# Graph network with a GRU: product of the messages behind the scan, buffers three deep, fused PSUM reads

### Which function is being tuned?

```python
def _gru_cell(x, h, W_ih, b_ih, W_hh, b_hh):
    gi = x @ W_ih.T + b_ih
    gh = h @ W_hh.T + b_hh
    i_r, i_z, i_n = jnp.split(gi, 3, axis=-1)
    h_r, h_z, h_n = jnp.split(gh, 3, axis=-1)
    r = jax.nn.sigmoid(i_r + h_r)
    z = jax.nn.sigmoid(i_z + h_z)
    n = jnp.tanh(i_n + r * h_n)
    return (1.0 - z) * n + z * h

# x (100000, 64), src and dst (50000,) with dst sorted, edge_attr (50000, 32)
h = x
msg_base = jax.nn.relu(edge_attr @ W1.T + b1) @ W2.T + b2
for _ in range(4):
    msg = msg_base * h[dst]
    agg = jax.ops.segment_sum(msg, src, num_segments=100000)
    h = _gru_cell(agg, h, W_ih, b_ih, W_hh, b_hh)
return _layernorm(x + h, axis=-1)          # over 64 columns, eps 1e-5
```

### What does the change do?

The product of the next group's messages stands directly behind the scan of the odd tick. In the same loop, VectorE's part of the dense half moves one tick later (its difference, gate and sum belong to half `tick - 2`, its product with the reset gate to half `tick - 1`), ScalarE's dense tanh goes to the end of the tick, the bias matmuls of the slots to TensorE's end of the tick, and the buffers `hTb`, `Rb`, `Zb` grow from two to three and `xTb` from three to four. The PSUM banks become one tensor, so that ScalarE's sigmoid and VectorE's two operations on the slots read two banks in one instruction instead of two. Ahead of the loop, more stages of the edge network run inside the sort, and the stores of the gathered `x` and the row gathers have other places.

```diff
@@ -56,8 +56,9 @@
 DENSE = 9800
 NYB = 10
 NOL = 4
-ROW_AT = 38
-ROW_STEP = 51
+ROW_AT = 37
+ROW_STEP = 45
+XI_BEFORE = 35
 PAUSE = 8
 
 
@@ -230,10 +231,10 @@
         BW = 2 * P
         d_in = [carve(BW) for b in range(4)]
         x_in = [carve(BW) for b in range(4)]
-        hTb = [carve(BW) for b in range(2)]
-        xTb = [carve(BW) for b in range(3)]
-        Rb = [carve(BW) for b in range(2)]
-        Zb = [carve(BW) for b in range(2)]
+        hTb = [carve(BW) for b in range(3)]
+        xTb = [carve(BW) for b in range(4)]
+        Rb = [carve(BW) for b in range(3)]
+        Zb = [carve(BW) for b in range(3)]
         Db = [carve(BW) for b in range(3)]
         y_b = [carve(BW) for b in range(NYB)]
         sq_b = [carve(BW) for b in range(2)]
@@ -242,7 +243,9 @@
         sq_n = [carve(GW) for b in range(2)]
         sum_n = [carve(GT) for b in range(2)]
 
-        bank = [ctx.enter_context(nc.psum_tensor(f"bank{b}", [P, 4 * P], F32)) for b in range(8)]
+        psum = ctx.enter_context(nc.psum_tensor("psum", [P, 8 * 4 * P], F32))
+        bank = [psum[:, b * 4 * P:(b + 1) * 4 * P] for b in range(8)]
+        slot_gates = [psum[:, (1 + 2 * b) * 4 * P:(3 + 2 * b) * 4 * P].rearrange("p (u f) -> p u f", u=4) for b in range(2)]
 
         def v3(a, u):
             return a.rearrange("p (u f) -> p u f", u=u)
@@ -292,11 +295,10 @@
             res, lay, k, p = [], "T", 0, 0
             for L, m, ls in phases():
                 if L != lay:
-                    work = len(ls) * (2 if m >= 15 else 1)
-                    res.append((kk[k], 0 if m >= 15 else min(work // 4, 1)))
+                    res.append((kk[k], 0 if m >= 15 else (len(ls) + 1) // 4 if len(ls) > 3 else 0))
                     k ^= 1
                     if m >= 15:
-                        res.append((pp[p], work // 5))
+                        res.append((pp[p], (len(ls) + 1) // 2))
                         p ^= 1
                     lay = L
                 k ^= len(ls) & 1
@@ -307,7 +309,7 @@
             return res + [(kk[k], 0), (pp[p], 0)]
 
         TURNS = turn_list()
-        MLP_FIRST = 3
+        MLP_FIRST = 5
         MLP_SORT = MLP_FIRST + sum(w for _, w in TURNS)
         MLP_TILES = (TILES - 16) // (GROUPS + 1 - MLP_SORT)
 
@@ -385,7 +387,7 @@
                     load_attr(i + 3)
                 sp.wait_ge(S["base_copied"], i + 1)
                 sp.dma_start(rows_of(i)[:, :, 0:XROW], v3(base_st[i % 3], GT)).then_inc(S[f"base_stored{i % 3}"], 16)
-                while xi_at < (i - 10 if i < MLP_SORT else MLP_SORT - 10 + (i - MLP_SORT) // 2):
+                while xi_at < i // 2 - 1:
                     store_xi(xi_at)
                     xi_at += 1
 
@@ -404,6 +406,9 @@
 
             load_x(0)
             load_x(1)
+            while xi_at < XI_BEFORE:
+                store_xi(xi_at)
+                xi_at += 1
             for n in range(TICKS_A):
                 if n < NA and UA[n][0] == 1:
                     j = UA[n][1]
@@ -416,7 +421,7 @@
                     sp.wait_ge(S["xm_ready"], j + 1)
                     rows = xm[j * 1024:(j + 1) * 1024, :].rearrange("(p u) f -> p (u f)", u=GT)
                     sp.dma_start(rows, xm_st[j % 2]).then_inc(S[f"xm_stored{j % 2}"], 16)
-                if n >= 2 and xi_at < GROUPS:
+                if n % 5 in (0, 2) and xi_at < GROUPS:
                     store_xi(xi_at)
                     xi_at += 1
                 if 4 <= n < NA + 4:
@@ -504,10 +509,10 @@
                     load_mask(k // 2 + 1)
                 if tick + 3 < HALVES:
                     load_dense(tick + 3)
-                if 3 <= tick < B_TILES + 3:
-                    store_dense(tick - 3)
-                if tick >= B_TILES + 12 and tick % 4 == 0:
-                    for m in range(tick - 12, tick - 8):
+                if 4 <= tick < B_TILES + 4:
+                    store_dense(tick - 4)
+                if tick >= B_TILES + 13 and (tick - 13) % 4 == 0:
+                    for m in range(tick - 13, tick - 9):
                         if m < HALVES:
                             store_dense(m)
 
@@ -734,17 +739,18 @@
                     mm = nc.tensor.transpose(bank[0][:, u * P:(u + 1) * P], xc[G % 3][:, (4 * b + u) * P:(4 * b + u + 1) * P], ident[:, :])
                 mm.then_inc(S["xt_ready"], 1)
 
-            def gates_s(k):
-                first = 1 + k % 2 * 2
+            def bias_s(k):
                 if k >= 2:
                     pe.wait_ge(S["rz_ready"], k - 1)
                     pe.wait_ge(S["s_pre"], k - 1)
                 for h in range(2):
-                    nc.tensor.matmul(bank[first + h][:, :], ones_bf[:, :], bias_rows[:, :], start=True, stop=False, skip_group_check=True)
+                    nc.tensor.matmul(bank[1 + k % 2 * 2 + h], ones_bf[:, :], bias_rows[:, :], start=True, stop=False, skip_group_check=True)
+
+            def gates_s(k):
                 pe.wait_ge(S["scanned"], k + 1)
                 pe.wait_ge(S["h_copied"], k + 1)
                 for u in range(4):
-                    mm = nc.tensor.matmul(bank[first + u // 2][:, u % 2 * 4 * HID:(u % 2 + 1) * 4 * HID], X[k % 2][:, u * P:(u + 1) * P],
+                    mm = nc.tensor.matmul(slot_gates[k % 2][:, u, :], X[k % 2][:, u * P:(u + 1) * P],
                                           gate_w[:, :], start=False, stop=(u == 3), skip_group_check=True)
                 mm.then_inc(S["sg_ready"], 1)
 
@@ -761,27 +767,27 @@
                 if m >= 1:
                     pe.wait_ge(S["b_z"], m)
                 for g in range(2):
-                    mm = nc.tensor.matmul(bank[5][:, g * BW:(g + 1) * BW], gate_pair[:, g * P:(g + 1) * P], hTb[m % 2], start=True, stop=True)
+                    mm = nc.tensor.matmul(bank[5][:, g * BW:(g + 1) * BW], gate_pair[:, g * P:(g + 1) * P], hTb[m % 3], start=True, stop=True)
                 mm.then_inc(S["b_grz"], 1)
                 if m >= 1:
                     pe.wait_ge(S["b_pre"], m)
                 if m >= B_TILES:
                     for a in range(2):
                         nc.tensor.transpose(bank[6][:, (2 + a) * P:(3 + a) * P], x_in[m % 4][:, a * P:(a + 1) * P], ident[:, :])
-                nc.tensor.matmul(bank[6][:, 0:BW], gate_pair[:, 2 * P:3 * P], hTb[m % 2], start=True, stop=True).then_inc(S["b_gn"], 1)
+                nc.tensor.matmul(bank[6][:, 0:BW], gate_pair[:, 2 * P:3 * P], hTb[m % 3], start=True, stop=True).then_inc(S["b_gn"], 1)
 
             def back_b(m):
                 pe.wait_ge(S["b_h"], m + 1)
                 if m >= 1:
                     pe.wait_ge(S["b_rows"], m)
-                pe.wait_ge(S["b_turn_copied"], min(m + 3, HALVES))
+                pe.wait_ge(S["b_turn_copied"], min(m + 4, HALVES))
                 for a in range(2):
                     cols = slice(a * P, (a + 1) * P)
                     if m < B_TILES:
                         mm = nc.tensor.transpose(bank[7][:, cols], Db[m % 3][:, cols], ident[:, :])
                     else:
                         nc.tensor.matmul(bank[7][:, cols], Db[m % 3][:, cols], center_pair[:, :], start=True, stop=False)
-                        mm = nc.tensor.matmul(bank[7][:, cols], xTb[m % 3][:, cols], center_pair[:, :], start=False, stop=True)
+                        mm = nc.tensor.matmul(bank[7][:, cols], xTb[m % 4][:, cols], center_pair[:, :], start=False, stop=True)
                 mm.then_inc(S["b_back"], 1)
 
             turn_b(0)
@@ -793,10 +799,12 @@
                     gates_s(last)
                 if tick < HALVES:
                     gates_b(tick)
-                if 2 <= tick < HALVES + 2:
-                    back_b(tick - 2)
+                if 3 <= tick < HALVES + 3:
+                    back_b(tick - 3)
                 if tick + 1 < HALVES:
                     turn_b(tick + 1)
+                if k is not None:
+                    bias_s(k)
 
         @block.scalar
         def _(act):
@@ -893,10 +901,7 @@
                 act.wait_ge(S["sg_ready"], k + 1)
                 if k >= 2:
                     act.wait_ge(S["s_h"], k - 1)
-                for h in range(2):
-                    rz = v3(RZs[k % 2], 4)[:, 2 * h:2 * h + 2, :]
-                    ins = nc.scalar.activation(rz, v3(bank[1 + k % 2 * 2 + h][:, :], 2)[:, :, 0:2 * HID], ACT.Sigmoid)
-                ins.then_inc(S["rz_ready"], 1)
+                nc.scalar.activation(v3(RZs[k % 2], 4), slot_gates[k % 2][:, :, 0:2 * HID], ACT.Sigmoid).then_inc(S["rz_ready"], 1)
 
             def tanh_s(k):
                 act.wait_ge(S["s_pre"], k + 1)
@@ -905,23 +910,23 @@
 
             def copy_turn_b(m):
                 act.wait_ge(S["b_turned"], m + 1)
-                if m >= 2:
-                    act.wait_ge(S["b_diff"], m - 1)
-                nc.scalar.copy(hTb[m % 2], bank[7][:, BW:2 * BW]).then_inc(S["b_turn_copied"], 1)
+                if m >= 3:
+                    act.wait_ge(S["b_diff"], m - 2)
```

(85 more changed lines are left out.)

### Where does the old version spend its time?

One profiled execution on the slowest core, in us unless ns is written; L12 is line 12 of the kernel. 1 busy time (PEld: TensorE's weight loads), 2 busy tenths in 40 slices (PEclk: granted clock), 3 DMA queues, 4 the chain that ended last, 5 costly groups with the idle time before them and its releaser, 6 DMA issues. The chain is left out here.

```text
span 4337.3 us, 58430 instructions
## 1 busy us (share of the span) xinstructions
PE 3073.0 (71%) x14599; PEld 2181.6 (50%) x14759; DVE 3378.2 (78%) x9218; ACT 2210.6 (51%) x5245; POOL 2973.1 (69%) x2757
## 2 busy tenths in 40 slices
PE   4579799999978878788888888888878887600000
PEld 2333344444446666666666667776767776500000
DVE  7888777777768888878878889999989998799600
ACT  1111278888866555656656666666666665311000
POOL 7777525666648777767777577766476776477777
PEclk9589899999989999999999999999999999855555
DMA  3766596777756565645555455556554444222100
GB/s 68 92 79 89 88 201 199 202 211 205 201 146 143 133 136 127 138 122 135 133 132 132 126 142 145 140 139 143 128 128 119 120 118 109 67 62 62 43 20 19
DMA packets 693015, 535.98 MB, mean 124 GB/s; under 512 B 432080, under 2 KB 563419, under 8 KB 692685
## 3 DMA queue, kind: packets, MB, share of 16 engines
q1 hardware_dynamic: 604877, 431.59, 39.6%
q0 software_dynamic: 87808, 100.64, 12.8%
HBM read 315.80 MB, written 218.81 MB: 123 GB/s over the span
## 5 line engine op out<-in xcount | busy, mean ns | idle before, releaser
L546 POOL DMA_INDIRECT early<-table,src_row x1176 | 1342.5, 1142 | 579.8 <-issue 363.1
L747 PE MATMUL bank<-gate_w,early 128*128 128x256 f32 x3136 | 785.6, 396 | 0.0
L747 PEld LDWEIGHTS bank<-gate_w,early 128*128 128x128 f32 x3136 | 628.4, 200 | 133.9 <-issue 8.0
L546 POOL DMA_INDIRECT early<-edge_rows,edge_idx x392 | 371.2, 947 | 332.5 <-issue 210.0
L1290 DVE TENSOR_TENSOR_SCAN early<-early,bank 64x512 f32<-64x512 f32 x392 | 497.2, 1268 | 110.7 <-PE bank L734 79.2
L546 POOL DMA_INDIRECT early<-xm,src_node x392 | 467.5, 1192 | 155.1 <-issue 119.2
L699 PE MATMUL bank<-dense,gate_pair 128*128 128x512 f32 x1176 | 544.6, 600 | 7.1 <-DVE dense L1242 5.4
L734 PE MATMUL bank<-ident,early 128*128 128x128 f32 x1568 | 254.6, 288 | 379.7 <-issue 342.9
L605 POOL DMA_INDIRECT out_dram<-msgb,rep_idx x392 | 399.6, 1019 | 170.8 <-issue 126.8
L764 PE MATMUL bank<-dense,gate_pair 128*128 128x256 f32 x1568 | 430.3, 398 | 90.5 <-ACT dense L910 88.5
L546 POOL DMA_INDIRECT msgb<-x_dram,early x392 | 387.7, 989 | 119.3 <-issue 119.3
(11 more groups left out here) (183 smaller groups left out, 6764.7 us busy)
## 6 DMA issues: line engine op xcount, KB each, us to landing
early<-run_mask SPq DMA_DIRECT2D x196, 256.0 KB
dense<-table SPq DMA_DIRECT2D x390, 128.0 KB
table<-dense SPq DMA_DIRECT2D x194, 256.0 KB, 2.3
table<-early SPq DMA_DIRECT2D x147, 256.0 KB, 2.1
early<-table SPq DMA_DIRECT2D x147, 256.0 KB, 4.3
xm<-dense SPq DMA_DIRECT2D x98, 260.0 KB, 4.1
table<-dense SPq DMA_DIRECT2D x195, 128.0 KB
dense<-x_dram SPq DMA_DIRECT2D x195, 128.0 KB
```

The lines of the kernel that those rows point to most:

```text
L546: pool.indirect_dma_start(out=o, out_offset=None, in_=rows, in_offset=bass.IndirectOffsetOnAxis(ap=idx, axis=0)).then_inc(s, 16)
L747: mm = nc.tensor.matmul(bank[first + u // 2][:, u % 2 * 4 * HID:(u % 2 + 1) * 4 * HID], X[k % 2][:, u * P:(u + 1) * P], gate_w[:, :], star ...
```

### What were the times without the change?

| | before |
|---|---|
| time, median of 3 | 4339.68 us |
| profiled execution | 4339.06 us, span 4337.3 us |
| TensorE matmul busy | 3073.0 us (71%) |
| VectorE busy | 3378.2 us (78%) |
| ScalarE busy | 2210.6 us (51%) |
| GpSimd busy | 2973.1 us (69%) |
| mean granted clock of TensorE | 0.892 |

### Did it help?

The kernel now needs 5.1% less time.

The kernel after takes 4115.77 us (median of four, 4107.13 to 4123.57) against 4338.96 us (4335.79 to 4341.48): a ratio of 0.9485, 95% interval 0.9465 to 0.9506. That is 223 us less, where 80 us less were forecast; the range of 4205 to 4315 us doesn't hold it. The profiled execution has a span of 4121.5 us against 4337.3 us.

The account below looks back on a forecast made before the run. GpSimd's gathers were taken to bound the first two steps, VectorE the last two. 4340 us less 75 us in the last two steps and 8 us ahead of the loop gave 4257 us, stated as 4260 us, range 4205 to 4315 us.

Parts of the forecast that it names:

- the direction: Whole kernel: faster with chance 0.84, the same 0.08, slower 0.08.
- what bounds each half: Tick loop: GpSimd's gathers bound the first two steps, VectorE the last two, busy 364 of 400 us there.
- the step from the first bound to "no change": First two steps: the diff takes no gather away, so they should stay as they are, at no gain.
- The first part: First two steps: GpSimd does nothing but gather, 1.49 us with its gap, eight per group, 5.97 us per tick.
- The second part: First two steps: with no gather taken away, the ticks should keep their length.
- The last two steps: VectorE's two waits, for tanh and transposes, go away: net 0.4 us x 190 ticks = 75 us.
- the fused operations: VectorE's fused pairs in the last two steps: may save 0.05 us more per tick.
- The new wait of the slots' difference for its tanh: VectorE's tick, last two steps: the difference, now before the scan, waits some 0.2 us for a later tanh.
- the gathers' own pace: Last two steps: gathers alone would need 5.7 us per tick, below the expected tick of about 6.1 us.
- Ahead of the loop: 17 more small matrix stages run inside the sort, VectorE's 26 us idle time shrinks: about 8 us net.
- behind it: After the loop: the final scatter is untouched.
- The way to the other side: TensorE's third gate matmul waits for the dense product; 0.5 us more per tick ends near 4440 us; slower has chance 0.08.

### Why was the prediction wrong?

The forecast was 4260 us; the kernel took 4115.77 us, 223 us less than before. In the traces 92 us of the gain lie in the first two of the four steps, 101 us in the last two, 13 us in the gaps between steps and 9 us ahead of the loop. So the gain has two causes of about the same size: in the first two steps each gather became shorter (1.054 instead of 1.185 us), and in the last two VectorE's waits and work per tick fell by 0.52 us. The forecast had the direction, and it had what bounds each half: GpSimd's gathers the first two steps, VectorE the last two. What failed was the step from the first bound to "no change", which put the gain of the first two steps at nothing; it hid 92 us.

**The cause that was missed: the gathers themselves became shorter.** The forecast said: in the first two steps GpSimd gathers without a pause, 1.49 us with its gap, eight per group, and as the change takes no gather away, these steps stay as they are. The first part holds. With one of the eight gathers of each group left out, and all other work kept, the kernel before took 5.43 us per tick in these steps instead of 5.89 us, and 6.42 us in the last two steps as ever, so gathers set that pace and only that one. The second part took the mean duration of a gather for a property of the gather. It is one of VectorE's order. Before, five products, differences and sums with both inputs in SBUF ran back to back in each tick, and the gathers that started among them took up to 2.2 us where a free one takes 0.94 us; 206 of 206 gathers over 1.75 us ended 0.82 us behind the last of the five. The change puts an operation on PSUM between them and one of the five ahead of the scan. The mean gather of the first two steps fell from 1.185 to 1.054 us, which is 4 x 0.131 = 0.52 us per tick, and the tick fell from 5.89 to 5.41 us: 92 us between the scans of the two steps. With the run of five put back into the kernel after and all else kept, the mean gather was 1.138 us, GpSimd again never waited for VectorE in these steps, the ticks took 5.83 us, and the kernel 4287.71 us. That is 172 us over the kernel after, of which about half lies in its last two steps, where VectorE's dense difference and its scan wait 52 us each again. TensorE's clock does not explain the first two steps: it was granted 0.942 there before, 0.973 after and 0.996 with the run of five put back, where the ticks were longer than with 0.973. In the kernel before, with the same operations in an order of dependent pairs, which puts gaps of 0.035 us into the run, the mean gather was 0.982 us.

The Trainium skill, "SBUF — State Buffer", section "SBUF: two separate sides", says that a VectorE instruction with two SBUF inputs and a GpSimd instruction that reads SBUF contend for one pair of ports, that whichever starts first holds it for its whole instruction, and that the other is blocked. The trace agrees in part. In the program a gather reads its column of row numbers from SBUF, and the 44 gathers of the kernel before that start during the first of the five instructions all end 0.82 us behind the end of that one. But the 306 that start during the second to fourth all end 0.82 us behind the fifth: they are held for the rest of the run, not for one instruction of 0.41 us. That a pair of ports is what they wait for, no run here shows; the runs show the times.

**The last two steps, right but too small.** The forecast gave them 75 us: VectorE is their bound, its waits of the dense difference for the tanh and of the scan for the transposes go away, and a tick falls by 0.4 us. They gave 101 us, 0.52 us per tick. In these two steps the first wait fell from 54.0 to 9.8 us and the second from 36.0 to 0.8 us, together 0.41 us per tick. VectorE's idle time per tick fell from 0.72 to 0.30 us, and its busy time by 0.10 us instead of the 0.05 us allowed for the fused operations; with these alone split again, one for each PSUM bank, the ticks took 0.10 us more. The new wait of the slots' difference for its tanh, put at 0.2 us per tick, was 12.1 us in 196 ticks, 0.06 us. The forecast also set the gathers' own pace there at 5.7 us; its terms, 1.15 us and 0.30 us, give 5.8 us, which changes nothing, as it was not reached before. The waits that went away depend on where the dense product with the reset gate stands: with it moved behind the two sums alone the last two steps took 6.09 us per tick instead of 5.90 us, and the kernel 4179.26 us.

**Ahead of the loop, near, but not firmly; behind it, right.** The first scan came 8.8 us earlier (forecast 8 us), and VectorE's idle time between 200 and 400 us shrank from 26.2 to 15.6 us. The closeness is partly luck: with the same code ahead of the loop the first scan came at 1273.4 to 1279.2 us in three traces with the old code and at 1270.4 to 1274.7 us in five with the new, 4.0 us apart in the mean. The final scatter took 527.3 us before and 527.2 us after. The three gaps between the steps gave 12.6 us that the forecast had not counted.

**The way to the other side did not come.** It was that TensorE's third gate matmul would wait for the dense product and pass that on to the next scan. TensorE does wait there (the matmul 128.4 us in the first two steps, and in the last two the transposes just ahead of it 51.2 us), but its transposes for the scan come in time: the scan waits 24.3 us for them in the whole loop, 79.2 us before. Put behind the sums, the same product does cost 63 us, so the chain is real and the new place is early enough.

**The product of the messages behind the scan,** which names the change, is a small part: with it back at the end of the tick the kernel took 4150.12 us, 34 us of the 223 us, and the first two steps took 5.38 us per tick, as short as the 5.41 us of the kernel after.

**Where the gathers start matters too.** With the dense product moved behind the two sums, four operations on SBUF alone follow each other, and yet the mean gather of the first two steps stayed at 1.05 us. In the ticks whose run is these four alone, 56 gathers of these steps start during the first of the four and are let go at its end, and only 4 during the second or third. In the last two steps 79 start during the second or third, all are held to the end of the fourth, and the mean rises from 1.02 to 1.10 us; there the gathers are not the bound.

What stays open: why a gather that comes during the first operation of a run gets in and a later one does not; where the product of the messages stands directly ahead of the run, the picture is less clean. And which of the regrouped waits gives how much of the last two steps was not taken apart further than the moves above: the deeper buffers, ScalarE's tanh at the end of the tick and the early bias matmuls were not tried alone.

### What carries over to other kernels?

Where GpSimd's gathers are the bound, ask what their duration depends on before taking it as given: sort them by their start within the tick, and if many end at the same moment, look at what VectorE was doing until shortly before. Then break VectorE's runs of operations with two SBUF inputs by putting work on PSUM, which has to be done anyway, between them. Look also at where in the run the gathers start, as a run that few of them meet costs little. A dependent operation directly behind its source also breaks a run, but costs VectorE time: in the kernel before it made the gathers shortest of all (0.98 us) and the kernel 65 us slower.

### What did the runs show of the hardware?

- A gather of 128 rows takes 0.94 us of GpSimd and up to 2.2 us beside VectorE. In the kernel before, all 206 gathers over 1.75 us end 0.82 us behind the last of five SBUF-only operations; with the run of five put back into the kernel after, 158 of its 170 gathers over 1.7 us do.
- In the kernel before, the 44 gathers that start during the first of the five end 0.82 us behind that first one; the 306 that start during the second to fourth end 0.82 us behind the fifth.
- Two gaps of 0.035 us in the run, from operations that wait for their predecessor's result, are enough: 4 of 1568 gathers took over 1.3 us instead of 308.
- Two TENSOR_TENSOR operations of 128x128 on PSUM against one of 128x256 over both banks, with ScalarE's sigmoid fused too, differ by 0.10 us of VectorE's time per tick for two such pairs.
